# Node degrees of a graph kernel: kept per unit and summed by block afterwards on TensorE, instead of added block by block on VectorE

**Profiler page.** The page is one execution under the profiler, slowest core; times in us unless marked ns, Lnnn a source line. Parts: engine busy times, 40 slices in busy tenths (PEclk is TensorE's granted clock), DMA queues, the critical chain, the costliest instruction groups (busy, mean ns, idle before and its releaser), DMA issues. The chain is left out here.

```text
span 8486.5 us, 205978 instructions
## 1 busy us (share of the span) xinstructions
PE 5755.5 (68%) x47384; PEld 4835.4 (57%) x47385; DVE 5380.3 (63%) x17135; ACT 4049.5 (48%) x12298; POOL 6113.6 (72%) x6748
## 2 busy tenths in 40 slices
PE   2777777777478887878864555554444578778887
PEld 2666666666366666666653444444444466657776
DVE  7666666666688888888875222222222477778888
ACT  4222222222377777777752222222222355558887
POOL 2777777777377777777762777777777766669998
PEclk9555555555699999999986555555555688989999
DMA  4222222222263333333340222222222233338887
GB/s 161 83 83 83 83 83 83 83 83 83 68 199 108 108 107 107 108 107 108 107 84 31 80 79 79 79 80 79 79 80 80 77 71 72 71 82 208 208 207 196
DMA packets 896744, 860.16 MB, mean 101 GB/s; under 512 B 351029, under 2 KB 750452, under 8 KB 896694
## 3 DMA queue, kind: packets, MB, share of 16 engines
q1 hardware_dynamic: 705928, 470.55, 21.7%
q0 software_dynamic: 184384, 386.29, 14.4%
q10 hardware_dynamic: 6382, 2.74, 0.1%
HBM read 529.46 MB, written 329.66 MB: 101 GB/s over the span
## 5 line engine op out<-in xcount | busy, mean ns | idle before, releaser
L1386 POOL DMA_INDIRECT rows_by_target<-send_msg,send_want x1660 | 1594.1, 960 | 651.7 <-issue 505.1
L1077 POOL DMA_INDIRECT layer_bt<-table_b,layer_row x1660 | 1567.4, 944 | 626.1 <-issue 488.7
L647 POOL DMA_INDIRECT rows_by_source<-sort_edge,sort_row_i x1612 | 1544.8, 958 | 644.4 <-issue 487.6
L1450 PE MATMUL send_ps_x<-lut_x,send_hot_t 128*128 x4980 | 871.5, 365 | 1034.4 <-ACT send_msg L1411 1022.5
L1450 PEld LDWEIGHTS send_ps_x<-lut_x,send_hot_t 128*128 128x128 bf16 x4980 | 648.5, 130 | 1213.1 <-issue 1142.7
L1430 DVE COPY send_msg<-send_ps_x 128x384 f32<-128x384 f32 x415 | 231.2, 557 | 1554.5 <-DMA rows_by_target<-send_msg,send_want 1554.5
L1236 PE MATMUL layer_ps_ag<-lut,layer_hot_t 128*128 x4980 | 840.2, 276 | 363.7 <-DVE layer_prod L1168 362.0
L1815 POOL TENSOR_SCALAR target_hot<-iota,target_dest,target_weight 128x128 f32<-128x128 f32 x902 | 777.3, 869 | 108.7 <-DVE target_weight L1903 102.2
L1403 ACT ACTIVATE send_hot_t<-send_ps_hot 128x512 bf16<-128x512 bf16 x415 | 247.8, 597 | 1192.2 <-PE send_ps_hot L999 1192.2
L1543 POOL TENSOR_SCALAR weights_hot<-iota,weights_row 128x128 bf16<-128x128 f32 x902 | 585.9, 663 | 293.5 <-DMA weights_row<-rows_by_target 286.8
L569 PE MATMUL sort_ps_attr<-ident,sort_raw 128*65 128x128 f32 x1612 | 414.7, 408 | 533.2 <-ACT sort_attr_t L615 524.2
(11 more groups left out here) (240 smaller groups left out, 13912.9 us busy)
## 6 DMA issues: line engine op xcount, KB each, us to landing
target_msg<-rows_by_target SPq DMA_DIRECT2D x451, 256.0 KB, 3.8
layer_row<-rows_by_source SPq DMA_DIRECT2D x415, 268.0 KB
weights_row<-rows_by_target SPq DMA_DIRECT2D x451, 136.0 KB, 2.6
target_line<-sources_by_target SPq DMA_DIRECT2D x451, 128.0 KB, 3.4
sort_raw<-edge_attr SPq DMA_DIRECT2D x402, 140.0 KB
rows_by_target<-fill_d SPq DMA_DIRECT2D x97, 392.0 KB, 12.6
layer_bt<-table_b,layer_row POOLq DMA_INDIRECT x1660
rows_by_target<-send_msg,send_want POOLq DMA_INDIRECT x1660, 2.4
```

The costliest lines, as they stand in the source:

```text
L647: nc.gpsimd.indirect_dma_start(c.rows_s[:, :], bass.IndirectOffsetOnAxis(row_i[:, q, 0, j:j + 1], 0), edge[:, q, j, :], None).then_inc(edg ...
L1077: nc.gpsimd.indirect_dma_start(bt[:, q, j, :], None, c.tab_b[0:pl.n, :], bass.IndirectOffsetOnAxis(row_i[:, q, j, DST:DST + 1], 0)).then_i ...
L1386: nc.gpsimd.indirect_dma_start(c.rows_d[:, :], bass.IndirectOffsetOnAxis(want[:, q, j:j + 1], 0), msg[:, q, j, :], None).then_inc(sent[q], 16)
L1450: last = t_.matmul(ps_x[t][:, j, 0:W], hot_t[:, t, j * P:(j + 1) * P], c.lut_x[:, bass.ds(blocks[j // UNIT[0]] * (3 * W) + k * W, W)], sta ...
```

**Timings so far.**

- time, median of 3 runs: 8489.23 us (8488.8 to 8491.29)
- profiled execution: its own time: 8488.29 us
- its span: 8486.5 us
- mean granted TensorE clock, as a share of full speed: 0.742
- busy: TensorE matmul, VectorE, ScalarE, GpSimd: 5755.5, 5380.3, 4049.5, 6113.6 us
- first instruction of VectorE in the weights pass: 6694.88 us
- its last sum of degrees (start): 7591.9 us
- first product of the target pass: 7607.48 us

**Reference program.**

```python
x = x + L0(relu(layernorm(x)))                # first layer
h = relu(layernorm(x))
row, col = edge_index
g = gelu(concat([h[row], h[col]]) @ mlp_w1 + mlp_b1)
edge_weight = sigmoid(g @ mlp_w2 + mlp_b2)[:, 0]
row_f, col_f = concat([row, loop]), concat([col, loop])
ew_f = concat([edge_weight, ones(n)])
deg = segment_sum(ew_f, col_f, n)             # the degrees
dinv = where(deg > 0, rsqrt(deg), 0)
norm = dinv[row_f] * ew_f * dinv[col_f]
out = segment_sum((h @ conv_w)[row_f] * norm[:, None], col_f, n) + conv_b
x = x + out
```

**Patch.** While the blocks of the units are worked out, their numbers are also kept as f32, a unit to a partition and column (unit = partition x 13 + column). In the weights pass VectorE reduces the three parts of a whole batch's degrees into `deg_unit`, at the group's own number, with one instruction; it loads no block numbers and adds nothing. `deg_unit` is set to zero ahead of the pass. In `scale_nodes` VectorE writes a one-hot table of the units' blocks, and TensorE takes thirteen rounds: a transpose of 128 units' columns, a copy by VectorE, and a product with the table that adds up in one PSUM bank. Then one is added for the loops, and the square root follows as before. The transposes of the source lines, which came first on TensorE in `scale_nodes`, come behind the rounds.

```diff
@@ -135,6 +135,7 @@
 
 
         c.last_run = sb("last_run", [P, 2, nb], i32)
+        c.unit_block = sb("unit_block", [P, pl.map // P])
 
         c.weights_in = ctx.enter_context(nc.semaphore("weights_in"))
         c.filled_d = ctx.enter_context(nc.semaphore("filled_d"))
@@ -160,7 +161,8 @@
         c.ew2 = sb("ew2", [P, 2, pl.tiles_d])
         c.ew = c.ew2[:, 0, :]
         c.tmeta = sb("tmeta", [P, pl.tiles_d, 3], bf16)
-        c.deg = sb("deg", [P, nb, 3])
+        c.deg = sb("deg", [P, nb])
+        c.deg_unit = sb("deg_unit", [P, pl.map // P * P])
         c.dtab = sb("dtab", [P, 3, nb], bf16)
         weights_pass(nc, c)
         scale_nodes(nc, c)
@@ -462,7 +464,7 @@
 
                 run_groups(sp, groups, 0, body, peel=1, after_first=fill)
                 x_loads = load_x(c, sp, c.accd, x_in)
-                sp.wait_ge(s_bot, 7)
+                sp.wait_ge(s_bot, 8)
                 for k in range(2):
                     sp.dma_start(c.blk_dram[k, :].rearrange("(p r) -> p r", p=P), bot_i[:, k, :]).then_inc(s_blkw, 16)
                 sp.wait_ge(s_blkw, 32)
@@ -548,12 +550,14 @@
                     dve.wait_ge(s_bot, 5)
                     v.tensor_scalar(bot[:, :, :], bot[:, :, :], float(nb - 1), None, ALU.min).then_inc(s_bot, 1)
                     dve.wait_ge(s_bot, 6)
+                    v.tensor_copy(c.unit_block[:, :], bot[:, 1, :]).then_inc(s_bot, 1)
                     v.tensor_copy(bot_i[:, :, :], bot[:, :, :]).then_inc(s_bot, 1)
 
                 v.tensor_copy(ps_iota[:, 0:nb], c.iota[:, 0:nb]).then_inc(iota_ready, 1)
                 dve.wait_ge(iota_ready, 1)
                 run_groups(dve, groups, 2, body, peel=1)
                 map_units()
+                dve.wait_ge(s_bot, 8)
 
             @block.tensor
             def _(pe):
@@ -1506,9 +1510,9 @@
         row_in = [s.sem(f"row_in{q}") for q in range(ROWS)]
 
         (half_ready, low_ready, high_ready, fields_ready, turned, hot_t_ready, p_ready, gelu_ready, prod_ready, logit_ready,
-         tanh_ready, part_ready, split_ready, degrees_ready, added, bias_ready, pool_step) = s.sems(
+         tanh_ready, part_ready, split_ready, degrees_ready, kept, bias_ready, pool_step) = s.sems(
             "half_ready low_ready high_ready fields_ready turned hot_t_ready p_ready gelu_ready prod_ready logit_ready "
-            "tanh_ready part_ready split_ready degrees_ready added bias_ready pool_step")
+            "tanh_ready part_ready split_ready degrees_ready kept bias_ready pool_step")
 
         def size(at):
             return BATCH if at.groups is None else min(BATCH, at.groups - (at.u // BATCH - 1) * BATCH)
@@ -1584,7 +1588,6 @@
             def _(dve):
                 v = nc.vector
                 w2 = c.w2_row[:, :].unsqueeze(1).to_broadcast([P, G, hid])
-                regs = [dve.alloc_register(f"dve_w_blk{j}") for j in range(BATCH)]
 
                 def high_hots(at, ahead):
                     q = at.slot(ROWS, ahead)
@@ -1618,17 +1621,11 @@
                     dve.wait_ge(part_ready, at.uses(BATCH, 0, -2) * 4 + 4)
                     v.tensor_tensor(split[:, k, 0:n, 2], weight[:, 0:n], split[:, k, 0:n, 1], ALU.subtract).then_inc(split_ready, 1)
 
-                def add_degrees(at):
+                def keep_degrees(at):
                     n, k = size(at), at.u // BATCH % 2
                     first = at.i * UNROLL + (at.u // BATCH - 1) * BATCH
-                    dve.load(regs, c.blk[1][0:1, bass.ds(first, BATCH)])
-                    blocks = [dve.snap(r, min_val=0, max_val=nb - 1) for r in regs]
                     dve.wait_ge(degrees_ready, at.uses(BATCH, 0, -1))
-                    for j in range(n):
-
-                        dve.wait_ge(added, first + (j + 1))
-                        dest = c.deg[:, bass.ds(blocks[j], 1), :]
-                        v.tensor_tensor(dest, dest, ps_deg[k][:, j:j + 1, :], ALU.add).then_inc(added, 1)
+                    v.tensor_reduce(c.deg_unit[:, bass.ds(first, n)], ps_deg[k][:, 0:n, :], AX.X, ALU.add).then_inc(kept, 1)
 
                 def body(at):
                     if at.has(4):
@@ -1638,12 +1635,13 @@
                     if batch_due(at, 1):
                         parts(at)
                     if batch_due(at, 3):
-                        add_degrees(at)
+                        keep_degrees(at)
 
                 v.tensor_scalar(b2_half[:, :], c.b2_col[:, :], 0.5, None, ALU.mult).then_inc(half_ready, 1)
-                v.memset(c.deg[:, :, :], 0.0).then_inc(added, 1)
+                v.memset(c.deg_unit[:, :], 0.0).then_inc(kept, 1)
+                dve.wait_ge(kept, 1)
                 run_steps(dve, groups, 4, TAIL, body, UNROLL)
-                dve.wait_ge(added, groups + 1)
+                dve.wait_ge(kept, -(-groups // BATCH) + 1)
 
             @block.tensor
             def _(pe):
@@ -1677,7 +1675,7 @@
                     slot = (at.u // BATCH - 1) * BATCH % UNROLL
                     pe.wait_ge(split_ready, at.uses(BATCH, 0, -1))
 
-                    wait(pe, added, at.uses(BATCH, 0, -3) * BATCH + 1)
+                    wait(pe, kept, at.uses(BATCH, 0, -2))
                     for u in range(n):
                         for j in range(G):
                             last = t_.matmul(ps_deg[k][:, u, :], hot[:, slot + u, j, :], split[:, k, u * G + j, :],
@@ -1702,8 +1700,14 @@
         rest = s.sb("rest", [P, nb])
         line = s.sb("line", [P, pl.lines, P], bf16)
         ps_line = [s.bank(f"ps_line{u}", 1, bf16) for u in range(2)]
-        s_step, s_root, s_deg, s_weight, turned, copied, stored = s.sems(
-            "s_step s_root s_deg s_weight turned copied stored")
+        NT = pl.map // P
+        by_unit = c.deg_unit[:, 0:P * NT].rearrange("p (u r) -> p r u", r=NT)
+        block_hot = s.sb("block_hot", [P, NT, nb])
+        deg_t = s.sb("deg_t", [P, 4, P])
+        ps_turn = [s.bank(f"ps_turn{u}") for u in range(2)]
+        ps_deg = s.bank("ps_deg")
+        s_step, s_root, s_deg, s_weight, s_hot, s_turn, s_copy, s_sum, turned, copied, stored = s.sems(
+            "s_step s_root s_deg s_weight s_hot s_turn s_copy s_sum turned copied stored")
         rows = [min(P, pl.tiles_d - k * P) for k in range(pl.lines)]
 
         with nc.Block() as block:
@@ -1718,8 +1722,14 @@
                     ins.then_inc(s_step, 1)
                     dve.wait_ge(s_step, n)
 
-                link(v.scalar_tensor_tensor(c.stat[:, 0, :], c.deg[:, :, 0], 1.0, c.deg[:, :, 1], ALU.add, ALU.add))
-                v.tensor_tensor(c.stat[:, 0, :], c.stat[:, 0, :], c.deg[:, :, 2], ALU.add).then_inc(s_deg, 1)
+                v.tensor_tensor(block_hot[:, :, :], c.unit_block[:, :].unsqueeze(2).to_broadcast([P, NT, nb]),
+                                c.iota[:, 0:nb].unsqueeze(1).to_broadcast([P, NT, nb]), ALU.is_equal).then_inc(s_hot, 1)
+                for r in range(NT):
+                    dve.wait_ge(s_turn, r + 1)
+                    wait(dve, s_sum, r - 3)
+                    v.tensor_copy(deg_t[:, r % 4, :], ps_turn[r % 2][:, 0:P]).then_inc(s_copy, 1)
+                dve.wait_ge(s_sum, NT)
+                v.tensor_scalar(c.stat[:, 0, :], ps_deg[:, 0:nb], 1.0, None, ALU.add).then_inc(s_deg, 1)
                 dve.wait_ge(s_root, 1)
                 link(v.reciprocal(c.dinv[:, :], c.stat[:, 1, :]))
                 link(v.tensor_copy(c.dtab[:, 0, :], c.dinv[:, :]))
@@ -1731,6 +1741,18 @@
 
             @block.tensor
             def _(pe):
+                def sum_units(r):
+                    pe.wait_ge(s_copy, r + 1)
+                    nc.tensor.matmul(ps_deg[:, 0:nb], deg_t[:, r % 4, :], block_hot[:, r, :], start=(r == 0),
+                                     stop=(r == NT - 1)).then_inc(s_sum, 1)
+
+                pe.wait_ge(s_hot, 1)
+                for r in range(NT):
+                    wait(pe, s_copy, r - 1)
+                    nc.tensor.transpose(ps_turn[r % 2][:, 0:P], by_unit[:, r, :], c.ident[:, :]).then_inc(s_turn, 1)
+                    if r:
+                        sum_units(r - 1)
+                sum_units(NT - 1)
                 for k, m in enumerate(rows):
                     wait(pe, copied, k - 1)
                     nc.tensor.transpose(ps_line[k % 2][0:m, 0:P], c.tmeta[:, k * P:k * P + m, 0], c.ident_b[:, :]).then_inc(turned, 1)
```

**Forecast.** VectorE was taken to set the weights pass's pace, with TensorE the second limit close behind. A gain of 113 us less 15 us for the new sum gave 98 us net: 8391 us, between 8355 and 8427 us.

**After the run.** Run time went down by 1.4%.

| | before | after |
|---|---|---|
| time, median (4 runs each) | 8489.91 us | 8367.64 us (8364.21 to 8370.67) |
| ratio | | 0.9856, 95% interval 0.9845 to 0.9868 |
| profiled execution: its time, its span | 8488.29, 8486.5 us | 8369.01, 8367.2 us |
| up to the weights pass | 6694.9 us | 6697.2 us |
| weights pass, to the start of the last sum of degrees | 897.0 us | 742.9 us |

The kernel is 122 us faster. The target pass was not touched by the change. Executions of one kernel lay within 6.5 us of each other.

The account below looks back on a forecast made before the run.

Parts of the forecast that it names:

- What VectorE saves: Weights pass: per batch, 1.48 us of adds and load replaced by one 0.2 us reduction, 145 us less over the pass.
- What TensorE allows: Weights pass: TensorE needs 6.0 us a batch, 6.8 us at clock 0.88, so only 113 us of the gain comes.
- The way to the other side: Weights pass clock falls towards 0.78, gaining only 28 us; thirteen rounds cost 2.5 us each; 8497 us; slower: chance 0.04.
- The sum by block: Ahead of the square root, not overlapped: thirteen rounds at 0.9 us, 12 us, plus 3 us for table, memset, last adds.

**Why the prediction was right, and where it was not.**

The forecast was 8391 us, 98 us less than before, with a range of 8355 to 8427 us; measured were 8367.64 us, 122 us less. The main cause of the gain is the one it named: in the weights pass VectorE set the pace, and it was relieved, in each batch of four groups, of four adds by block and of a load of four registers. The pass went from 897.0 to 742.9 us. With the loads alone taken out of the kernel before it took 848.2 us (48.8 us), and the other 105.3 us came with the adds; with the adds taken out first they gave 121.6 us and the loads 32.5 us. Without the loss in the target pass that is told below, the kernel would have taken some 8344 us (an estimate, 8367.64 less 23.3), below the range: that the total fell inside it was partly luck.

**What VectorE saves.** The forecast counted 1.48 us out and 0.2 us in for a batch, 145 us over the pass. This was right in kind and a little small: the loop of sixteen groups fell from 31.25 to 25.61 us, 1.41 us a batch. In most batches (84 of 113) the instruction behind the reduction of 0.16 us starts 0.08 us after it, so before it has ended.

**What TensorE allows.** This is the step that failed. The forecast multiplied: TensorE needs 6.0 us a batch at full clock, its mean granted clock is 0.88, so 6.8 us, and of the 145 us only 113 would come. The pass ran at 6.40 us a batch. A part of the miss is in the sum itself: 7.95 less 6.8 is 1.15 us a batch, 130 us, where the forecast wrote 1.0 us and 113 us without a reason. The rest is in the clock, which did not stay. In a stretch of 100 us it was 0.88 before, with TensorE 81.80 us busy and 1143 matmuls started, and 1.00 after, with 85.74 us and 1373; TensorE's wait for the split weights fell in the pass from 87.8 to 18.9 us. A mean of 0.88 is a mixture of its two levels, 1.2 and 2.4 GHz: between 6750 and 7400 us the clock fell to the lower one 36 times before and 3 times after. It was read as a property of the work. With a third of the look-up's products left out as well, the pass took 741.2 us in place of 742.9, so after the change TensorE does not set the pace. Why the clock rose is not settled. It rose as VectorE was relieved: with the loads alone taken out the mean was 0.92 from 6750 to 7400 us, with only the adds taken out 0.99, against 0.89 before and 0.99 after. But TensorE's waits alone do not explain it: with the lighter look-up its waits for the split weights and for gelu were back at 57.5 and 46.0 us, and it was busy for 526.40 of 650 us at a clock of 0.99, where the kernel before had it busy for 521.24 of 650 us at 0.89. The Trainium skill, "TensorE: Matmul & The Clock Gate" (What's actually happening), says that the clock is set by how busy the array has lately been; the step from 0.88 to 1.00 with fewer waits agrees with that in its direction, while the two busy times of nearly the same size at 0.89 and 0.99 show that a mean over 650 us does not tell which clock comes.

**The way to the other side.** The forecast gave 4% to a slower kernel, by a clock that falls towards 0.78. In the weights pass it went the other way, and the rounds of the new sum took 0.64 us and not 2.5 us.

**The sum by block.** Taken at 0.9 us a round and 15 us in all; the rounds take 0.64 us (two in 1.29 us) although the granted clock was 0.50, and the stretch between the passes grew by 9.1 us. The 0.9 us supposed that a round waits for its own copy; with two PSUM banks the transpose of the next round fills that time and TensorE never pauses.

**What the forecast did not have.** The target pass, which the change does not touch, went from 857.3 to 880.6 us and gave back 23.3 us, more than the whole sum by block costs. With 107 semaphore increments that nobody waits for put into VectorE's program ahead of this loop and nothing else, so that the loop stood where it had stood before the change, the pass took 857.1 us. With the loop at a third place it took 867.3 us. So where a loop lies in an engine's program changes what a round of it costs: 0.21 us in each 7.6 us here, 0.08 us of it at the branch and 0.11 us at the instruction ahead of it, on an engine whose delays that pass feels. The forecast's total was close because two misses leaned against each other: TensorE's limit (41 us too little gained in the weights pass, 154 against 113) and the target pass (23 us that the forecast did not take off). Of what is left of the 24 us by which the gain was larger, the sum by block gives 6 us (15 forecast, 9.1 measured); 2.3 us went in the passes ahead, and the two profiled executions differ 3 us less than the medians.

The Trainium skill, "Runtime: NRT & Kernel Launch" (Instruction fetch mechanics), says that instructions are fetched in blocks of 256 and that a branch breaks the fetch ahead where its target lies outside the two blocks at hand. By that, a loop inside one block pays nothing, and one with the edge of two blocks inside it can pay if the block of its start has been given up when it branches back. The runs neither confirm nor refute this, as none shows where an edge lies. They do show that the two slow places of the loop (begun at 1511 and at 1537, 7.80 and 7.68 us) share two delays. The first instruction behind the branch starts 0.27 us after it in place of 0.19 us, and instruction 1575 of the program, which lies in both loops, starts 0.11 us late; in the one begun at 1537 a wait hides this second delay. The two places at which the loop pays neither (1602 and 1618, both 7.59 us) lie behind that instruction. An edge near instruction 1575 would fit all four; what rule it is stays open.

**What to carry to other kernels.**

Where an in-order engine never waits and shows "issue" between short instructions, count what an instruction costs from start to start: here a load of four registers cost VectorE 0.43 us a batch (48.8 us over 113) and four adds of three numbers 0.93 us more (105.3 us over 113) than the one reduction that took their place. Take each of two such parts out alone if you can, since the shares depend on the order (32.5 and 121.6 us the other way round). Do not carry the mean clock of TensorE over to a kernel in which another engine has been relieved. And after any change of code length compare the loops behind it, which were not touched, for the time from the last instruction ahead of the branch to the first behind it.

**What the runs showed of the hardware.**

- The same loop of 66 VectorE instructions took 7.59 us begun at instruction 1618, 7.68 us at 1537 and 7.80 us at 1511 of its program; in the one with the adds kept it began at 1602 and took 7.59 us. The loss shows as idle time of VectorE that no semaphore explains: 0.27 us in place of 0.19 us from the branch to the first instruction behind it at 1511 and 1537, and 0.11 us at instruction 1575.
- TensorE's granted clock was 0.89 in a stretch of 650 us with the engine busy for 521.24 us, and 0.99 in another with 526.40 us.
- 107 semaphore increments in a row on VectorE lengthened the stretch that they stood in by 8.8 us, some 0.08 us each.
- A load of four registers in each batch, 0.34 us long by itself, cost 48.8 us over 113 batches when four adds followed (0.43 us each), but 32.5 us when one reduction followed (0.29 us each, with an estimated 2 to 5 us of the 32.5 owed to the branch).
